# A two-layer vision model with two expert layers: the first expert layer's block of 256 rows made of two pieces of 128

**Profile.** One profiled execution on the slowest core, in us unless ns is written; L12 is line 12 of the kernel. 1 busy time (PEld: TensorE's weight loads), 2 busy tenths in 40 slices (PEclk: granted clock), 3 DMA queues, 4 the chain that ended last, 5 costly groups with the idle time before them and its releaser, 6 DMA issues.

```text
span 1315.9 us, 23032 instructions
## 1 busy us (share of the span) xinstructions
PE 993.7 (76%) x6149; PEld 817.5 (62%) x6149; DVE 875.1 (67%) x3329; ACT 493.3 (37%) x1347; POOL 666.7 (51%) x669
## 2 busy tenths in 40 slices
PE   5999999999998516666666166666617999999960
PEld 2566667666665405555555156566517999999960
DVE  1588787777877416666665457777735888888853
ACT  1344344344433201111111155555505566565630
POOL 1034455355445336777777406556672555555540
PEclk9999999999998658888878667766758999999985
DMA  9655665665520055454454245555337777777739
GB/s 372 267 201 208 226 213 176 226 211 212 202 86 27 22 173 150 146 148 144 145 149 122 91 137 173 166 161 173 110 119 253 255 236 244 254 245 242 247 94 352
DMA packets 116244, 242.76 MB, mean 184 GB/s; under 512 B 20574, under 2 KB 87097, under 8 KB 109920
## 3 DMA queue, kind: packets, MB, share of 16 engines
q1 hardware_dynamic: 83168, 198.42, 45.5%
q0 software_dynamic: 20544, 34.71, 8.0%
q10 hardware_dynamic: 12480, 9.04, 2.1%
HBM read 196.41 MB, written 51.66 MB: 189 GB/s over the span
## 4 chain that ended last, share of the span: by engine, by line
PE 50%; DMA 15%; DVE 13%; issue 10%; POOL 7%; ACT 3%; SPq 3%; POOLq 0%; DVEq 0%; ACTq 0%
PE ps L683 11%; PE ps L668 9%; PE ps L519 7%; DMA xin<-results_L 7%; POOL results_L L1599 5%; PE ps L516 5%; PE ps L580 2%; PE ps L564 2%; DMA out<-xin 2%; DMA results_L<-xin 2%; PE ps L653 2%; DMA xin<-lists_L 2%; DVE ntok L1110 2%; PE ps L537 2%; PE ps L530 1%
## 5 line engine op out<-in xcount | busy, mean ns | idle before, releaser
L1599 POOL DMA_INDIRECT results_L<-xin x352 | 344.5, 979 | 212.9 <-DVE xin L1416 133.3
L1585 POOL DMA_INDIRECT lists_L<-rows,slots x160 | 192.1, 1200 | 277.8 <-issue 277.8
L683 PEld LDWEIGHTS ps<-xin,hTb 128*128 128x128 f32 x1664 | 221.0, 201 | 9.9 <-DVE hTb L1376 1.0
L683 PE MATMUL ps<-xin,hTb 128*128 128x128 f32 x1664 | 225.6, 284 | 0.8 <-DVE hTb L1376 0.8
L519 PE MATMUL ps<-xin,w_emb 128*128 128x512 f32 x384 | 180.6, 602 | 10.2 <-DMA w_emb<-in_w_main 10.2
L1585 POOL DMA_INDIRECT lists_L<-xin,slots x130 | 125.2, 963 | 117.0 <-DVE slots L1287 79.3
L653 PE MATMUL ps<-ident,xin 128*128 128x128 f32 x352 | 83.0, 323 | 127.8 <-DMA xin<-lists_L 127.3
L958 ACT ACTIVATE hTb<-ps,xin 128x256 f32<-128x256 f32 x320 | 125.3, 474 | 107.0 <-PE ps L668 107.0
L653 PEld LDWEIGHTS ps<-ident,xin 128*128 128x128 f32 x352 | 44.1, 157 | 147.6 <-DMA xin<-lists_L 147.5
L828 ACT ACTIVATE xTb<-ps 128x256 f32<-128x256 f32 x96 | 36.8, 383 | 232.8 <-PE ps L653 232.8
L1397 DVE TENSOR_SCALAR xin<-xin 128x128 f32<-128x128 f32 x352 | 112.3, 375 | 0.0
(11 more groups left out here) (207 smaller groups left out, 2077.9 us busy)
## 6 DMA issues: line engine op xcount, KB each, us to landing
xin<-in_x_main SPq DMA_DIRECT2D x48, 1536.0 KB, 6.9
xin<-in_w_L SPq DMA_DIRECT2D x80, 578.0 KB
xin<-lists_L SPq DMA_DIRECT2D x176, 132.0 KB
xin<-results_L SPq DMA_DIRECT2D x26, 640.0 KB, 8.2
xin<-in_w_L SPq DMA_DIRECT2D x96, 128.0 KB
xin<-in_distance SPq DMA_DIRECT2D x13, 640.0 KB, 5.1
results_L<-xin POOLq DMA_INDIRECT x352
xin<-in_difference SPq DMA_DIRECT2D x7, 640.0 KB, 6.6
```

The source lines that it names most:

```text
L683: mm = pe.matmul(o, hTb[p2][:, f, q * 128:(q + 1) * 128], w2[:, f * D:(f + 1) * D], start=(f == 0), stop=(f == l.FC - 1))
L1585: pool.indirect_dma_start(out=lists[l.name], out_offset=bass.IndirectOffsetOnAxis(ap=slots_of(l, g, h)[:, t, k:k + 1], axis=0), in_=buf[:, ...
L1599: pool.indirect_dma_start(out=results[l.name], out_offset=bass.IndirectOffsetOnAxis(ap=xblk[u][:, q, PLACE:PLACE + 1].bitcast(U32), axis=0 ...
```

**Starting point.**

| what | value |
| --- | --- |
| time, median of 3 runs | 1318.46 us (1315.35 to 1319.65) |
| the profiled execution: its time, its span | 1317.68 us, 1315.9 us |
| last scatter of rows into L0's lists issued at | 476.0 us |
| first `t2` of L0, last `t2` of L0 start at | 492.6 us, 729.0 us |
| last result scatter of L0 ends on GpSimd, lands | 741.8 us, 744.2 us |
| ScalarE's copy of a block's transposed rows (L828) | 0.383 us |
| `t2` matmul (L664, 2 a block), 128x256, mean | 0.469 us |
| `t3` matmul (L683, 4 a block), 128x128, mean in 520 to 700 us | 0.312 us |
| gating of 128 rows on VectorE (L1416, 2 a block) | 0.346 us |
| engines busy over the span | TensorE 76%, VectorE 67%, GpSimd 51%, ScalarE 37% |

**Computes.**

```python
# D = 128 wide tokens, E = 32 experts of 128 hidden units, the 2 best of each token
sel = sigmoid(xt @ expert_sel.T)
sel_val, sel_idx = top_k(sel, 2)
w = zeros((T, E)).at[arange(T)[:, None], sel_idx].add(sel_val)
h = relu(einsum('td,edh->teh', xt, keys))
out = einsum('teh,te,ehv->tv', h, w, values)
...
# the second expert layer: E = 16, 512 hidden units, gelu, the 2 best of each token
```

**Patch.** A list piece of L0 is 128 rows, and a block of 256 rows is two pieces, each with its expert's weights. The table has 162 entries (the most pieces that any routing can need is 161) and so L0 has 81 blocks. Each piece is loaded by itself: 128 KB of weights and 66 KB of rows. SyncE loads the first piece of each block, and both of the first two blocks; ScalarE loads the second piece of the others, six blocks ahead of the block that TensorE finishes, after its copy for the block two ahead. `t2` is split by piece. Pads are 128 rows long in L0, and their places are read from the table four at a time in both layers. L1 keeps its block of one piece and its 80 blocks.

```diff
-        most = (TOKENS * TOP + experts * (block - 1)) // block
+        most = (TOKENS * TOP + experts * (self.piece - 1)) // self.piece
         self.unroll = unroll
-        self.blocks = -(-most // unroll) * unroll
+        self.blocks = -(-most // parts)
+        self.entries = self.blocks * parts
...
-L0 = Layer(1, "L0", 32, 128, 256, ROWS, GROUPS)
-L1 = Layer(2, "L1", 16, 512, 256, WIDE, MG)
+L0 = Layer(1, "L0", 32, 128, 256, 2, ROWS, GROUPS)
+L1 = Layer(2, "L1", 16, 512, 256, 1, WIDE, MG)
...
             with eng.Fori(0, l.E // 8) as e:
-                for u in range(4):
-                    at = eng.value_load(tb.fr[0:1, bass.ds(half * (l.E // 2) + 4 * e + u, 1)], min_val=0,
-                                        max_val=l.E * l.room - l.block)
-                    eng.dma_start(room[bass.ds(at, l.block), :].rearrange("(p q) w -> p (q w)", q=l.Q), pad)\
+                places = tb.fr[0:1, bass.ds(half * (l.E // 2) + 4 * e, 4)]
+                for at in nc.values_load_multi_w_load_instructions(places, engines=[engine], min_val=0,
+                                                                   max_val=l.E * l.room - l.piece)[1]:
+                    eng.dma_start(room[bass.ds(at, l.piece), :].rearrange("(p q) w -> p (q w)", q=q), pad)\
                         .then_inc(T.pads_in, 16)
...
+        def load_part(eng, l, u, j, part):
+
+            k = K[l.name]
+            i = l.unroll * j + u
+            w, q = l.W, l.piece // 128
+            entry = eng.value_load(tb.entry[0:1, bass.ds(l.parts * i + part, 1)], min_val=0, max_val=l.E * l.step - 1)
+            e, r = entry // l.step, entry % l.step
+            if not (isinstance(i, int) and l is L0 and i < l.unroll):
+                eng.wait_ge(k.y_out[u], k.y0[u] + 16 * l.Q * j)
+            eng.dma_start(wblk[u][:, part * w:(part + 1) * w], a[f"w_{l.name}"][bass.ds(e * 128, 128), :])\
+                .then_inc(k.blk_in[u], 16)
+            eng.dma_start(xblk[u][:, part * q:(part + 1) * q, :].rearrange("p q w -> p (q w)"),
+                          lists[l.name][bass.ds(r, l.piece), :].rearrange("(p q) w -> p (q w)", q=q))\
+                .then_inc(k.blk_in[u], 16)
+
+        AHEAD, BOTH = 6, 2
+
         def sp_blocks(sp, l):
...
             def load(u, j):
...
+                load_part(sp, l, u, j, 0)
+                if l.parts > 1 and isinstance(j, int) and l.unroll * j + u < BOTH:
+                    load_part(sp, l, u, j, 1)
...
                         if l is L0:
-                            mm = pe.matmul(bank_h(p2, f), wblk[b][:, cols_f], xTb[p2][:, 0:n_tok], start=True,
-                                           stop=True)
+                            for q in range(l.parts):
+                                of_part = slice(q * l.piece, (q + 1) * l.piece)
+                                mm = pe.matmul(bank_h(p2, f)[:, of_part], wblk[b][:, q * l.W:q * l.W + 128],
+                                               xTb[p2][:, of_part], start=True, stop=True)
...
+                def load(u, j, n):
+                    load_part(act, l, (u + n) % U, j + (u + n) // U, 1)
+
-                works = [(xT, 2)] if l is L0 else [(high, 2), (gelu, 1)]
+                works = [(xT, 2), (load, AHEAD)] if l is L0 else [(high, 2), (gelu, 1)]
+                if l is L0:
+                    dispatched(act, l)
+                    for i in range(BOTH, AHEAD):
+                        load_part(act, l, i, 0, 1)
...
+                def step(u, j):
                     for f, lead in works:
+                        if not beyond(l, u, j, lead):
                             f(u, j, lead)
```

More of the change, by code:

```diff
@@ L61, with __init__ @@
 class Layer:
-    def __init__(self, turn, name, experts, hidden, block, rows, groups, unroll=NB):
+    def __init__(self, turn, name, experts, hidden, block, parts, rows, groups, unroll=NB):
         self.turn = turn
@@ L68, in __init__ @@
         self.Q = block // 128
-        self.shift = block.bit_length() - 1
-        self.room = TOKENS + block
+        self.parts, self.piece = parts, block // parts
+        self.shift = self.piece.bit_length() - 1
+        self.room = TOKENS + self.piece
         self.step = experts * self.room + 1
-        most = (TOKENS * TOP + experts * (block - 1)) // block
+        most = (TOKENS * TOP + experts * (self.piece - 1)) // self.piece
         self.unroll = unroll
-        self.blocks = -(-most // unroll) * unroll
+        self.blocks = -(-most // parts)
+        self.entries = self.blocks * parts
+        self.rounds = self.blocks // unroll
+        self.turns = [len(range(u, self.blocks, unroll)) for u in range(unroll)]
         self.W = 2 * hidden + (self.FC + D if self.FC > 1 else 0)
-L0 = Layer(1, "L0", 32, 128, 256, ROWS, GROUPS)
-L1 = Layer(2, "L1", 16, 512, 256, WIDE, MG)
+L0 = Layer(1, "L0", 32, 128, 256, 2, ROWS, GROUPS)
+L1 = Layer(2, "L1", 16, 512, 256, 1, WIDE, MG)
 SMALL = 3 * D + SEQ + L0.E + L1.E + 4
@@ L179, with __init__ @@
 class BlockSignals:
-    def __init__(self, sem, i0, j0, y0, first=None):
-        self.i0, self.j0, self.y0 = i0, j0, y0
+    def __init__(self, sem, before=None, first=None):
+        self.i0 = before.blocks if before else 0
+        self.in0 = [32 * before.parts * turns if before else 0 for turns in (before or L0).turns]
+        self.y0 = [16 * before.Q * turns if before else 0 for turns in (before or L0).turns]
         if first is None:
@@ L214, in dram @@
             return nc.dram_tensor(name, shape, F32, kind="Internal").ap()
-        lists = {l.name: dram(f"lists_{l.name}", [l.E * l.room + l.block, ROW]) for l in (L0, L1)}
+        lists = {l.name: dram(f"lists_{l.name}", [l.E * l.room + l.piece, ROW]) for l in (L0, L1)}
         results = {l.name: dram(f"results_{l.name}", [TOKENS * TOP, D]) for l in (L0, L1)}
@@ L360, in build @@
         S = {l.name: LayerSignals(sem, halves, l.name) for l in (L0, L1)}
-        K = {"L0": BlockSignals(sem, 0, 0, 0)}
-        K["L1"] = BlockSignals(sem, L0.blocks, L0.blocks // NB, 16 * L0.Q * L0.blocks // NB, K["L0"])
+        K = {"L0": BlockSignals(sem)}
+        K["L1"] = BlockSignals(sem, L0, K["L0"])
         m_in = halves("m_in")
@@ L409, in rounds, with beyond @@
         def rounds(eng, l, body):
[L411 to L414, removed]
+            U = l.unroll
+            for i in range(U):
+                body(i, 0)
+            with eng.Fori(1, l.rounds - 1) as j:
+                for u in range(U):
                     body(u, j)
+            for i in range(U * (l.rounds - 1), l.blocks):
+                body(i % U, i // U)
+        def beyond(l, u, j, n):
+            return isinstance(j, int) and l.unroll * j + u + n >= l.blocks
         def pads(eng, l, half):
-            pad = padrows[:, 0:l.Q, :].rearrange("p q w -> p (q w)")
+            q = l.piece // 128
+            pad = padrows[:, 0:q, :].rearrange("p q w -> p (q w)")
             room = lists[l.name]
@@ L422, in pads @@
             if half == 0:
-                eng.dma_start(room[l.E * l.room:, :].rearrange("(p q) w -> p (q w)", q=l.Q), pad)\
+                eng.dma_start(room[l.E * l.room:, :].rearrange("(p q) w -> p (q w)", q=q), pad)\
                     .then_inc(T.pads_in, 16)
             eng.wait_ge(T.fr_ready, l.turn)
+            engine = mybir.EngineType.SP if half == 0 else mybir.EngineType.Activation
             with eng.Fori(0, l.E // 8) as e:
-                for u in range(4):
-                    at = eng.value_load(tb.fr[0:1, bass.ds(half * (l.E // 2) + 4 * e + u, 1)], min_val=0,
-                                        max_val=l.E * l.room - l.block)
-                    eng.dma_start(room[bass.ds(at, l.block), :].rearrange("(p q) w -> p (q w)", q=l.Q), pad)\
+                places = tb.fr[0:1, bass.ds(half * (l.E // 2) + 4 * e, 4)]
+                for at in nc.values_load_multi_w_load_instructions(places, engines=[engine], min_val=0,
+                                                                   max_val=l.E * l.room - l.piece)[1]:
+                    eng.dma_start(room[bass.ds(at, l.piece), :].rearrange("(p q) w -> p (q w)", q=q), pad)\
@@ L431, in pads, with dispatched @@
                         .then_inc(T.pads_in, 16)
+        def dispatched(eng, l):
+            s = S[l.name]
+            eng.wait_ge(T.tables_ready, l.turn)
+            eng.wait_ge(T.pads_in, 16 * (l.E + 1) + (16 * (L0.E + 1) if l is L1 else 0))
+            for n, scattered in enumerate(s.scattered):
+                eng.wait_ge(scattered, 16 * TILES * TOP * len(range(n, l.groups, len(s.scattered))))
+        def load_part(eng, l, u, j, part):
[11 more added lines that the diff above has]
+                .then_inc(k.blk_in[u], 16)
@@ L433, in sp_blocks @@
+        AHEAD, BOTH = 6, 2
         def sp_blocks(sp, l):
-            s, k = S[l.name], K[l.name]
-            room = lists[l.name]
             pads(sp, l, 0)
[L437 to L441, removed]
-            def load(u, j):
[L444 to L452, removed]
```

(53 more changed lines are left out.)

**Outcome.**

| | before | after |
| --- | --- | --- |
| median | 1319.06 us (1315.35 to 1319.77, 4 runs) | 1280.16 us (1277.19 to 1281.71, 4 runs) |
| profiled execution: time, span | 1317.68 us, 1315.9 us | 1281.71 us, 1279.9 us |
| L0: table of list ends ready (L1342, after L1367) | 463.6 us | 464.6 us |
| L0: first and last result scatter start | 497.8 us, 742.1 us | 499.6 us, 707.4 us |
| L0: scatters, mean from start to start | 192, 1.279 us | 162, 1.291 us |

What follows compares the result with a forecast made beforehand. GpSimd's scatters were taken to pace L0's blocks, with ScalarE's ring just above that pace at 2.62 us a block. 1318.5 less 28 (blocks) less 5 (start) is 1285.5, given as 1285 us, range 1271 to 1307.

Steps and rivals of the forecast that it cites:

- the blocks: L0's blocks: 96 at 2.50 us are 240 us; 81 at 2.62 us are 212 us, 28 us less.
- the start of the layer: Before L0's blocks: pads by fours worth about 7 us, extra loads give back about 2 us, 5 us net gained.
- The ring through ScalarE: L0's blocks: scatters, landing, ScalarE's copy and TensorE's work close a ring over 4 blocks, 10.2 to 10.7 us.
- pads read by fours: Before L0's blocks: pads done before the last row scatter and so off the path, worth about 7 us.
- extra loads: L0's start: two pieces by SyncE for block 0, four by ScalarE before its first copy, cost about 2 us.
- The traffic: L0's blocks: 128 KB more a block on about 365 KB, DMA share roughly 0.7, somewhat longer landings.
- The way to slower: L0's blocks: ScalarE's ordered wait with slower landings, 3.3 us a block, kernel near 1340 us; chance of slower 0.06.

**Why the prediction was right, and which of its terms were off.**

The time was forecast at 1285 us, range 1271 to 1307, and 1280.16 us were measured: right in direction, and 39 us gained where 33 were forecast. Two terms were off, in opposite directions: the blocks gave 36.5 us where 28 were forecast, and the start of the layer lost 0.8 us where 5 were to be gained. That the sum came as near as 6 us is in part luck.

**The main cause: 15 blocks fewer, at the two scatters' price each.** The forecast held that GpSimd's scatters pace the first expert layer, that the change drops 96 blocks to 81, and that no other engine's work in a block matters. With the count alone put back to 96, the changed kernel took 1318.01 us, the time of the kernel before (ratio 1.001, 0.9996 to 1.0024). So the count is the gain, 37.9 us for 15 blocks, 2.52 us each; and it makes no difference that the added blocks hold only pad rows: the last 30 scatters of that kernel stand 1.280 us apart. That GpSimd is the pace was shown by a third scatter for every block: 81 more took 102.8 us in one execution, 1.27 us each, at a spacing of 1.280 us against 1.279 us in the kernel before.

The forecast took 2.50 us a block, 48 scatters counted in 60 us. From start to start it is 1.279 us, 2.56 us a block: a count in a short window is a few per cent off, and 15 blocks are worth 38.4 us and not 37.5.

**The ring through ScalarE, sized at 2.62 us a block.** The forecast said that ScalarE now waits in order for block i - 2's scatters before it copies for block i + 3, that this closes a ring over four blocks of 10.2 to 10.7 us, and took 2.62 us a block, 28 us gained. The mechanism was right. With the load moved to seven blocks ahead, which closes the same ring over three blocks, the kernel took 1335.9 us, 56 us more than changed and 1.5% more than before; a round there took 10.0 us, with a first product slowed to 1.23 us under a granted clock of 0.52. 10.0 us over four blocks is 2.5 us, under the 2.56 us of two scatters, so 2.62 us was the mis-sized term.

The forecast's sum for the ring came near 10.0 us by errors that offset each other. It counted 2.3 us for two scatters and then 3.6 us until they had landed. But the 3.6 us were a gap of 0.62 us and a landing of 2.98 us that is counted from the second scatter's start, so the second scatter stood in the sum twice: from the first start to the second landing it was 4.3 us in the kernel before and 4.7 us in that round, and not 5.9 us. `t3` was summed after `t2`, and runs beside the relu and the restoring of the rows, 0.97 us, which the sum left out. And from the end of the gating to the scatter's start GpSimd took 0.8 us, where all handovers together were given 0.4 to 0.8 us.

In the changed kernel the blocks pass at 2.58 us (1.291 us a scatter), the excess mostly in single gaps of about 0.3 us; with the load five blocks ahead the spacing was 1.278 us, without such gaps. At six ahead it varies from trace to trace: it was 1.302 us over the first 162 scatters with the count put back, and 1.306 us with the pads read by ones, where the next scatter came 2.99 us after the last behind a landing of 4.96 us. The medians at five and six blocks ahead are level (1280.17 and 1280.16 us), so what the ring costs at six is not shown in the time. The blocks' stretch became 36.5 us shorter, not 28.

By the Trainium skill ("DMA: Bandwidth & Descriptors", the section on the anatomy of one DMA, SWDGE (gpsimd) path) a transfer issued from GpSimd takes about 2.0 us plus its bytes over 436 GB/s; for a scatter of 64 KB that is 2.15 us, an estimate from that page. The trace agrees where nothing follows: the last scatter of the first expert layer had landed 2.14 us after its start (2.11 us before the change). In the middle of the changed kernel's stream the ring's wait for a landing, counted from the same start, was 3.1 to 3.9 us, and the ring has to be summed with that. The same section calls descriptor generation small and puts most of the 2 us on the completion. For these scatters of 128 rows the issue was not small: GpSimd was marked busy for 0.97 us of the 2.14 us, and it started one only every 1.28 us, and that set the stage. What it does in that time the profile does not show.

**The start of the layer, sized at 5 us gained.** The forecast gave 7 us to pads read by fours, since they would be done before the last row scatter, and took 2 us off for extra loads. Neither size held. By fours, SyncE's sixteen pads are issued in 15.3 us and not 20.5 us, but the last took 3.97 us to land where it took 1.75 us; after the table of list ends the pads had landed at 19.6 us instead of 22.6 us (18.8 to 19.1 us in the other traces by fours), and they still were the gate. With the pads alone read by ones again the changed kernel took 1286.06 us, 5.9 us more, of which its trace ties 2.5 us to the pads and 2.4 us to a wider spacing of the scatters. Against that 3.0 us stand the loads: SyncE loads both pieces of the first two blocks, and TensorE's order (rows of blocks 0 and 1 transposed before the first product) makes it wait for the fourth load, issued 7.1 us after the pads had landed, where the second load, 3.6 us after them, was enough before; it also took 0.6 us longer to land. The first product came 1.1 us later against the table than before, the first scatter 0.8 us later. So the start gave nothing where 5 us were forecast. What the loads cost there is read from the two traces; no run took them out.

**The traffic.** The forecast put the DMA engines' share at about 0.7, with longer landings; 0.67 was measured, 202 GB/s for 145, and the landings in the chain took 3.1 to 3.9 us where they had taken 2.6 to 3.2 us. GpSimd's spacing did not rise with it: at five blocks ahead, under a share of 0.69, it was 1.278 us. The way to slower that the forecast named, ScalarE's ordered wait, is the one that the kernel with seven blocks ahead took: 3.27 us a block. One block less of slack turns this gain of 3% into a loss of 1.5%.

The sum in the traces: 36.5 us from the blocks, less 0.8 us at the start, are 35.7 us. The spans differ by 36.0 us and the medians by 38.9 us. The table of list ends, behind the same code in all, was ready between 459.4 and 464.6 us in the traces of this study, so 2 or 3 us of a difference between two traces can't be given to a cause.

**What to carry to other kernels.**

When a stage is a fixed number of equal blocks and one engine's issue paces it, time goes with the count: fewer, better filled blocks gain even where each moves more data, as here (202 GB/s in place of 145). The pace is read from starts of successive instructions, gaps included. Before a second engine takes over loads, write down what its ordered wait now stands ahead of: the length of that ring over the number of blocks that it spans has to stay below the pace. Here a ring of 10.0 us over four blocks widened the scatters' spacing from 1.278 us to between 1.29 and 1.31 us, and over three blocks it lost 56 us; one constant lies between the two. When such a ring is summed from rows, see where each row begins, or a transfer's issue is counted twice. The first blocks of a stage see the extra loads one after the other, even where the steady state hides them.

**What the runs showed of the hardware that was not expected.**

- A scatter whose rows are all dropped by the bounds check costs GpSimd as much as a full one: 0.97 us busy and 1.28 us to the next.
- GpSimd's spacing of scatters did not depend on the DMA load: 1.279 us at a share of 0.49, 1.278 us at 0.69.
- TensorE at half clock through a whole stage (granted clock 0.50 with three scatters a block, against 0.86) cost nothing there, since it waited anyway: the 128x128 first product took 0.46 us on the mean for 0.36 us.
- The last of SyncE's pads of 128 rows took 3.0 to 4.0 us to land in the five traces where pads were read and issued by fours, and 1.68 us where they were issued by ones, as the pads of 256 rows before (1.75 us). So part of what denser issue gained was lost in the landing.
